# Unread matmuls in TensorE's planned gaps, and layer 3's self pairs with one exp instruction

### What is the reference?

```python
q = einsum('btc,hcd->bhtd', ln(x), wq) + bq      # k, v alike
scores = einsum('bhtd,bhsd->bhts', q, k) * hd ** -0.5
scores = where(tril, scores, -inf)
p = softmax(scores, axis=-1)
o = einsum('bhts,bhsd->bhtd', p, v)
x = x + o @ m_proj_w + m_proj_b
```

### What does the change do?

Layer 3's self pairs join the lowered ones. While the planner arranges the queues, a gap of 0.8 us or more ahead of a TensorE step of layer 0, 1 or 3 puts an "idle" entry in front of that step: up to 16 bf16 matmuls of 112x448, by 0.7 of the planned gap at 0.19 us each, into the ring bank that the next job will use. The gap itself and the planner's clock are left as they are. The bank's last save is waited for first; no entry is made where the planner has that save end more than 0.3 us after the gap began. The results are read by nobody.

```diff
-LOWER = (1,)
+LOWER = (1, 3)
+WARM = (0, 1, 3)
...
+    def fill(self, step, now, since):
+
+        x = step.x
+        if (x.layer if step.kind == "job" else x.octet.layer) not in WARM or now - since < 0.8:
+            return
+        if len(self.ring) >= RING:
+            end = self.steps["save", self.ring[-RING]].end
+            if end is None or end > since + 0.3:
+                return
+        self.order["T"].append(("idle", (len(self.ring), min(16, int(0.7 * (now - since) / 0.19)))))
...
                 if step is None:
                     continue
+                if e == "T":
+                    self.fill(step, now, free["T"])
                 left -= 1
...
+                if kind == "idle":
+                    tensor_idle(pe, wait, *x_)
+                    continue
                 j = x_
...
+        def tensor_idle(pe, wait, index, count):
+
+            if index >= RING:
+                wait.saves([plan.ring[index - RING]])
+            for _ in range(count):
+                pe.matmul(ring[index % RING][0:S, 0:4 * S], ident_b[0:S, 0:S], causal_b[0:S, :, :], start=True, stop=True)
```

### What did one profiled run look like?

One profiled execution on the slowest core, in us unless ns is written; L12 is line 12 of the kernel. 1 busy time (PEld: TensorE's weight loads), 2 busy tenths in 40 slices (PEclk: granted clock), 3 DMA queues, 4 the chain that ended last, 5 costly groups with the idle time before them and its releaser, 6 DMA issues.

```text
span 4774.5 us, 82536 instructions
## 1 busy us (share of the span) xinstructions
PE 4398.0 (92%) x28960; PEld 3068.3 (64%) x28960; DVE 3302.2 (69%) x6593; ACT 2751.1 (58%) x7946; POOL 2635.9 (55%) x4388
## 2 busy tenths in 40 slices
PE   7999999778888888889999999999999999999998
PEld 4545455455656565666666666666667778777777
DVE  6778777766676766676666666666666676666665
ACT  5767767677777777773333333333344666666664
POOL 6888878766566555554444444444454444444443
PEclk9999999877888888889999999999999999999999
DMA  5666656533333333334344344433332000000000
GB/s 153 126 123 131 126 119 128 116 61 67 61 67 66 61 65 61 66 82 102 72 78 75 76 72 79 76 71 81 73 78 65 15 22 19 15 22 19 15 18 7
DMA packets 984139, 337.48 MB, mean 71 GB/s; under 512 B 949040, under 2 KB 965680, under 8 KB 982320
## 3 DMA queue, kind: packets, MB, share of 16 engines
q1 hardware_dynamic: 983728, 332.22, 34.0%
HBM read 82.53 MB, written 14.68 MB: 20 GB/s over the span
## 4 chain that ended last, share of the span: by engine, by line
PE 70%; POOL 14%; issue 5%; DVE 5%; DMA 3%; ACT 3%; SPq 0%; POOLq 0%; ACTq 0%; DVEq 0%
PE ring L1482 48%; PE score L1411 8%; POOL e L2025 7%; PE ring L1425 4%; PE ring L1463 3%; POOL halves L2008 3%; POOL e L2022 2%; PE ring L1471 2%; DMA probs<-halves 2%; DMA planes<-halves 1%; PE ring L1422 1%; ACT e L1609 1%; PE ring L1446 1%; DVE probs L1796 1%; DVE nmax L1744 1%
## 5 line engine op out<-in xcount | busy, mean ns | idle before, releaser
L2025 POOL TENSOR_SCALAR e<-e,rsum 112x375 f32<-112x375 f32 (+1 forms) x2048 | 1220.1, 612 | 1255.1 <-DVE rsum L1768 1221.8
L1609 ACT ACTIVATE e<-score,nmax 112x375 f32<-112x375 f32 (+1 forms) x2048 | 1038.7, 534 | 402.6 <-DVE nmax L1744 399.9
L1744 DVE TENSOR_REDUCE nmax<-score 112x2 f32<-112x750 f32 (+1 forms) x1152 | 1071.9, 949 | 182.3 <-PE score L1411 179.4
L1482 PE MATMUL ring<-h,weights 128*128 128x224 f32 x3840 | 915.1, 376 | 57.8 <-DVE work L1896 42.2
L1482 PEld LDWEIGHTS ring<-h,weights 128*128 128x128 f32 x3840 | 733.5, 199 | 229.8 <-issue 103.2
L1411 PE MATMUL score<-keys,q 64*112 64x375 f32 (+2 forms) x3584 | 643.6, 499 | 143.5 <-ACT e L1609 131.1
L1796 DVE COPY probs<-planes 128x1344 uint16<-128x1344 uint16 x512 | 476.7, 932 | 180.2 <-DMA planes<-halves 174.4
L1482 PE MATMUL ring<-ctx,weights 128*128 128x375 f32 x1536 | 584.8, 504 | 0.7 <-DVE heads L1861 0.7
L1482 PE MATMUL ring<-weights,ctx 128*128 128x512 f32 (+4 forms) x1536 | 581.5, 511 | 0.1
L1411 PEld LDWEIGHTS score<-keys,q 64*112 64x112 f32 (+2 forms) x3584 | 224.3, 166 | 466.9 <-ACT e L1609 210.7
L2022 POOL TENSOR_SCALAR e<-e,rsumw 112x375 f32<-112x375 f32 (+1 forms) x1024 | 506.5, 512 | 30.1
(11 more groups left out here) (131 smaller groups left out, 5864.7 us busy)
## 6 DMA issues: line engine op xcount, KB each, us to landing
ctx<-ctx_t SPq DMA_DIRECT2D x128, 375.0 KB, 3.3
out_t<-x SPq DMA_DIRECT2D x64, 224.0 KB, 2.2
x<-out_t SPq DMA_DIRECT2D x48, 224.0 KB, 2.6
planes<-halves SPq DMA_TRANSPOSE x512, 3.5
weights<-weights SPq DMA_DIRECT2D x7, 1024.0 KB, 5.2
probs<-halves SPq DMA_TRANSPOSE x320, 2.7
x<-x_t SPq DMA_DIRECT2D x16, 224.0 KB, 3.1
weights<-weights SPq DMA_DIRECT2D x1, 3328.0 KB, 11.7
```

Of the source, the lines that this page charges most:

```text
L1482: ins = pe.matmul(out_, a, b_, start=n == 0, stop=n == len(parts) - 1)
L1609: ins = nc.scalar.activation(e_of(u)[:, n * width:(n + 1) * width], score_bank(u)[0:S, n * width:(n + 1) * width], ACT.Exp, bias=minus, sc ...
L1744: ins = dve.tensor_reduce(to, src, AX, ALU.max, negate=True)
L2025: ins = nc.gpsimd.tensor_scalar(mine, mine, rsum[0:S, slot(u), n:n + 1], 0.0, ALU.mult, ALU.add)
```

### What were the times without the change?

| what | value |
|---|---|
| time, median of 3 runs (lowest, highest) | 4764.19 us (4751.64, 4764.62) |
| profiled execution: its time, its span | 4776.33 us, 4774.5 us |
| TensorE busy | 4398.0 us, 92% of the span |
| VectorE busy | 3302.2 us, 69% |
| ScalarE busy | 2751.1 us, 58% |
| GpSimd busy | 2635.9 us, 55% |
| mean granted TensorE clock | 0.945 |
| chain that ended last | TensorE 70%, GpSimd 14%, issue 5%, VectorE 5%, DMA 3%, ScalarE 3% |

### What happened to the run time?

Faster: a run takes 1.6% less time than it did.

The kernel now takes 4683.51 us (median of 4 runs, 4680.64 to 4689.36) beside 4760.92 us of the kernel before in the same comparison: the ratio is 0.9842, 95% interval 0.9823 to 0.986. The profiled execution has a span of 4687.6 us. TensorE is busy 4479.1 us, of which 999 unread matmuls (line 1412) are a part, and the mean granted clock is 0.983.

What follows compares the result with a forecast made beforehand. The prediction took TensorE to bound the kernel, in layer 1 below its full clock rate. Its terms: 4764 - 75 + 20 - 10 gives 4699, with a little from layer 0 4695 us, range 4615 to 4775.

Steps and rivals of the forecast that it cites:

- 12% of layer 1's TensorE time is clock, 120 us.: Layer 1: unread matmuls in planner-foreseen gaps keep the clock up, taking 120 of some 1,000 us busy time off TensorE.
- About 62% of the chain is TensorE, so 75 us, less 20 for unread matmuls that come late.: Layer 1: about 75 us of the TensorE saving reaches the end, minus 20 us for fillers holding up real work.
- The charge for late unread matmuls: Layer 1: fillers placed by the planner's gaps, not the real ones, hold up real work where late; 20 us charged.
- Layers 0 and 3 run at nearly the full clock and can gain or lose only about 10 us together.: Layers 0 and 3: granted clock already 0.97 to 1.00, so only about 10 us together to gain or lose.
- Lowering layer 3's self pairs frees score banks and ScalarE sooner; I count 10 us gained.: Layer 3: a self pair's eight exps become one, VectorE gets a subtraction and a sum; 10 us gained.
- The way to the other side: Layer 1: clock stays near 0.85, slow filler bursts delay the chain, 4810 us; slower by over 0.3% had chance 0.15.
- a little from layer 0: Layer 0: a small unitemised gain, taking the forecast from 4699 to 4695 us.

### Why was the prediction right in its time, and which steps missed?

The main cause of the gain is TensorE's clock in layer 1. Before, the engine paused often there and the granted clock of the layer was 0.83, a mix of 1.2 and 2.4 GHz; with unread matmuls in the gaps it was 0.95. With them in layer 1 alone, and nothing else of the change, the kernel took 4694.5 us beside 4757.7 us, a ratio of 0.9867 (0.9852 to 0.9882), where the whole change has 0.9842 (0.9823 to 0.986). The entries by themselves do little: with one unread matmul in each of the same places, behind the same waits, the clock was 0.85 and the ratio 1.0012. That kernel was 16 us faster than the one with only layer 3's self pairs lowered (4764.4 and 4780.3 us), so the entries and their single matmuls carry at most 16 of the 97 us between that one and the whole change.

The Trainium skill, on the page "TensorE: Matmul & The Clock Gate", in its section on the HAM clock gate, says that the engine's default state is throttled and that activity releases the throttle. The trace agrees: with 0, 117, 289 and 626 unread matmuls in layer 1 its granted clock was 0.83 to 0.84, 0.85, 0.92 and 0.95.

Point by point:

- **"12% of layer 1's TensorE time is clock, 120 us."** The total came out: the work that counts fell from 1046.0 us to 925.2 us (1071.2 busy less 146.0 of unread matmuls), 121 us. That the two agree so closely is partly luck. The 12% were read from one shape, the 128x224 product, and supposed that the full clock comes back; the clock came back to 0.95, and that product fell only from 403 to 388 ns over the layer. Others had more to win: the product with 128x375 went from 575 to 505 ns, the one with 128x256 from 490 to 386.
- **"About 62% of the chain is TensorE, so 75 us, less 20 for unread matmuls that come late."** Net 55 us were forecast. Layer 1 is 79 us shorter between the two profiles, and its unread matmuls alone brought 63 us in the timed comparison. Two profiles of kernels with the same order of layer 1's work and no unread matmuls differ by 13 us in that layer, so the timed 63 us is the better size. The share of the chain was a fair guide, as the 121 us of TensorE time did not all reach the end: while TensorE's products fell from 51% to 37% of the chain, GpSimd's weighing rose from 9% to 19%. The charge for late unread matmuls cannot be read off by itself, but such a cost exists: with twice as many, 1,294 in layer 1, its clock was 0.96, hardly above 0.95, 17.9% of the chain was unread matmuls, and the kernel took 4785.1 us, ratio 1.0058 (1.0041 to 1.0075).
- **"Layers 0 and 3 run at nearly the full clock and can gain or lose only about 10 us together."** Too small for the unread matmuls. In layers 0, 1 and 3, without the lowering, they took 86 us off (4676.5 us beside 4762.6), in layer 1 alone 63 us, so some 20 us came from layers 0 and 3. No timed run parts the two; in the profiles layer 3 went from 1232 to 1220 us and layer 0, 865 to 877 us long in all of them, shows no clear change. The clock of layer 3 looked full in the one stretch that was read (1.00), but over the layer it was 0.98: in eight of the 14 streams that could be compared TensorE ran slow for a while behind short waits (four products in 1.94 us instead of 1.04).
- **"Lowering layer 3's self pairs frees score banks and ScalarE sooner; I count 10 us gained."** This is the step that failed, in its sign. With the lowering alone, and no unread matmul anywhere, the kernel took 4780.3 us beside 4757.7, ratio 1.0047 (1.0032 to 1.0062), about 22 us slower. The wait for ScalarE did vanish (20.1 us in 16 waits), and that was all I had looked at. But the exps of before ran on ScalarE, beside VectorE. Lowered, the maxima, subtractions and sums of two pairs stand in one line on VectorE, and in the stream looked at the weighing on GpSimd began 8.65 us after the first masking matmul instead of 7.83. TensorE then waited for it in one piece, 16 waits with 50.5 us in total, and came out of it slow in all of the 14 streams that could be compared (the four products took 1.73 to 1.94 us), where before it did so in eight of the 14. Its idle time in the layer grew by 9 us, its busy time by 16, and the clock was 0.96 instead of 0.98. The saving on ScalarE was also smaller than eight exps of 407 ns and their reads suggest: they overlap, and one exp began every 0.33 us.
- **Why this miss did not show in the time.** In the whole change up to 16 unread matmuls stand in just that wait. In layer 3 it shrank from 50.5 us to 7.5 us in 16 waits, and the clock was 1.00. With the unread matmuls and no lowering the kernel took 4676.5 us, ratio 0.982 (0.9804 to 0.9836), beside 0.9842 for both. So the second half of the change brought nothing; whether it costs some 0.2% the intervals leave open.
- **The way to the other side** (clock unchanged, bursts in the way, 4810 us) did not happen at this amount. Twice the amount ends near it, 4785 us, by only half of that route: the bursts were in the way, though the clock was up.

A gain of 69 us was forecast and 77 us came, 4683.5 us for 4695. Layer 1 brought 8 us more than its term (63 for 55). For the other layers 14 us were forecast and the remaining 14 us came, but this match is luck: the 14 us were to come from the lowering and a little from layer 0, and they came from unread matmuls. The range 4615 to 4775 us was far wider than these terms needed.

### What carries over to other kernels?

Where TensorE paces a stage and its granted clock there is below 1, compare the durations of several shapes with the same shapes in a stage at full clock: that gives the TensorE time to be won. The chain's share by the engine was a fair guess here at how much of it reaches the end: 62% of 120 us made 75, the profiles showed 79 and the timed runs 63. Fill gaps with unread matmuls, and try the amount both ways, since half as many gave 4706 us, this amount 4684 us and twice as many 4785 us. Before work is moved between engines to cut instructions, count which of its steps then stand in line on one engine between producer and consumer: here 2.1 us more on VectorE per pair cost more than the exps saved on ScalarE, although TensorE no longer waited for ScalarE.

### What did the runs show of the hardware?

- TensorE's waits cost more than their length here. After one gap of 3.4 to 4.0 us per stream in layer 3, four products of 128x256 took 1.73 to 1.94 us in all 14 streams that could be compared; where TensorE did not slow down they took 1.04 us. Short gaps were not always harmless either: in the kernel before, with waits of 1.36 and 0.98 us in a stream, the same products took 1.93 or 1.94 us in eight of those streams and 1.04 in six.
- The clock answered to the unread matmuls in steps that got smaller: in layer 1 from 0.85 with 117 of them to 0.92 with 289, 0.95 with 626 and 0.96 with 1,294.
- An exp of 112x112 took about 405 ns and the read of its accumulator 236 ns in layer 3, but they overlapped: in the stream looked at, sixteen exps with their reads began 0.33 us apart, so a self pair's eight held ScalarE for some 2.7 us. One exp of 112x896 took 945 ns there.
